# Moving the cross-attention normalise and the value bias from VectorE to GpSimd, with a ScalarE copy out of PSUM

## The chip, the cores and the metric

One core of a Trainium2 chip. The metric is the device time of one launch in microseconds. A core has five engines that run beside each other: TensorE (PE; its weight loads are shown as PEld), VectorE (DVE), ScalarE (ACT), GpSimd (POOL) and SyncE (SP), which here only issues DMAs (its queue is SPq). Each takes its instructions in the order in which they are written, and waits on semaphores for the others.

## The reference

For 16 batches of 128 tokens with 256 channels, a gated cross-attention block is followed by a gated causal block:

```python
x = x + jnp.tanh(g_xattn[0]) * _L0_xattn_ref(_layernorm(x, axis=-1), ctx_2048, mask, mask, Wq, bq, Wk, bk, Wv, bv)
x = x + jnp.tanh(g_ffn[0]) * _L0_ffn_ref(_layernorm(x, axis=-1), W_gate, W_qkv)
```

The cross block takes the 128 tokens as its channel axis, so the projections mix tokens:

```python
q = jnp.einsum('oc,bct->bot', Wq, target) + bq[None, :, None]
k = jnp.einsum('oc,bcs->bos', Wk, source) + bk[None, :, None]
v = jnp.einsum('oc,bcs->bos', Wv, source) + bv[None, :, None]
dot = jnp.einsum('bhdt,bhds->bhts', q, k) / math.sqrt(HEAD_DIM)      # 16 heads of 8
dot = mask * dot - (1.0 - mask) * NEG
out = jnp.einsum('bhts,bhds->bhdt', jax.nn.softmax(dot, axis=-1) * mask, v)
```

The second block is a causal attention whose keys and values are those of the head that a gate picks for each token. The change concerns two steps of the first block: the layer normalisation `(x - mean) / sqrt(var + eps)` ahead of the query projection, and the `+ bv` of the values.

## The kernel before

All of `x` lies in SBUF as `xs`. The program of each engine is written out by hand as a series of cross steps (s = -3 to 17) and then causal steps (1 to 16; the first few of a pipeline's start run inside the last cross steps). One cross step has an inner loop of 16 heads, h = 0 to 15, and works on several batches at once: it takes the row maxima of the scores of batch s+1 (`max_scores` on TensorE, L592, and a reduction on VectorE, L1068), the exponentials and value products of batch s (`exp_scores` L618, the exponential on ScalarE L860, `value_product` L633; these lag 11 heads, so that head 0 of batch s is taken at h = 11), the outputs of batch s-2, and it lets one new batch in, batch s+4 (`entering`; in steps -3 to -1 batches 0, 1, and then 2 and 3 together). Where one batch enters in step s the order of its work is:

- VectorE takes the moments of its rows (`moments`, three parts), GpSimd raises the variance to the power -0.5 (`inverse_std`, L453), VectorE writes the normalised rows `xn` (`normalise`, L1013) at h = 3.
- TensorE projects q and k at h = 6 (`project_qk`, L573 and L574) into PSUM bank `BANK_C`; ScalarE copies them out with the bias (`qk_raw`) at h = 6 and 7.
- TensorE projects v into the same bank at h = 9 (`project_v`, L580), once q and k are out; VectorE adds the bias `bv` on the way out of PSUM at h = 10 (`v_sum`, L1095). The next use of the bank waits for that (semaphore `v_added`).
- q and k are split into three bf16 levels, which keeps the float32 products exact enough: GpSimd multiplies by the mask (`qk_f`, L487); ScalarE copies to bf16 (the high level, h = 10 and 11); GpSimd subtracts it (the first remainder `qk_rest`, L491); ScalarE copies that (the middle level, h = 13 and 14); GpSimd subtracts again (the last remainder, L509, which is the low level). Between the two remainders GpSimd writes the values into `v_cols` with four products (L504), for which it needs `v_sum`.
- SyncE writes the levels to HBM as soon as the last remainder is there (`write_levels`, six DMAs), loads them back in another arrangement (`load_stack`), and loads the context and mask of a later batch (`load_inputs`). All of it goes through one queue in this order: `load_max`, `write_levels` and `load_stack`, `load_inputs`, and in step -1 the weights of the second block (`wqkv_rows`, `wgate_rows`). In step 0 TensorE waits for those at h = 4 (`turn_ffn_weights`, L667).

On GpSimd, step -3 also fills `v_cols` (`fill_values`) and step -1 makes the causal masks (`fill_causal`). At h = 15 ScalarE copies the value products of the batch before out of PSUM (`pv_out`); the value product at h = 0 of the next step waits for that. PSUM banks for the maxima: three in turn; for the exponentials: two.

Of the kernel before, what the change touches and what calls it, by code (L numbers as in the profile page):

```python
# [26 lines left out]
ALU = mybir.AluOpType  # L27
# [3 lines left out]
P = 128  # L31
# [18 lines left out]
DMA = 16  # L50
# [47 lines left out]
def flamingo_kernel(nc, x, ctx_in, mask, g_xattn, g_ffn, Wq, bq, Wk, bk, Wv, bv, W_gate, W_qkv, out):  # L98
    B, T, C = x.shape
# [3 lines left out]
    PT = C // P  # L103
# [15 lines left out]
    with ExitStack() as stack:  # L119
# [102 lines left out]
        S = {}  # L222
        for name in (

            "weights_in x_first x_second x_rest bias_in gates_in bv_in maskrow_in mask_in qkv_in "

            "const_ready pool_chain dve_chain fill_ready ones_in causal_ready w_transposed w_copied "
            "wf_transposed wf_copied "
            "bias_ordered bias_mm bias_copied tanh_done aug_ready maskT_mm maskcol_ready aug_written vcols_zero vcols_ready "

            "norm_stats rstd_ready xn_ready qk_mm v_mm qk_copied v_added qk_masked qk_high qk_resid qk_mid qk_low v_ready "
            "scores_max max_taken max_split maxT_mm maxT_copied scores_exp exp_done pv_done pv_copied "
            "outT_mm attn_normed attnT_mm x_updated "

            "f_stats f_rstd f_xn f_xnT_mm f_xnT f_kv_mm f_gq_mm f_logit f_gate_e f_selected f_q_copied f_q_high f_q_resid f_q_mid "
            "f_q_low f_kT_in f_kT_mm f_kT f_scores_max f_max_taken f_max_split f_maxT_mm f_maxT_copied f_scores_exp "
            "f_exp_done f_masked f_pv_done f_pv_copied f_outT_mm f_y_ready f_out_ready"
        ).split():
            S[name] = sem(name)
# [200 lines left out]
        def _(pool):  # L440
# [13 lines left out]

            def fill_values():
# [20 lines left out]
            def cross_step(s):  # L476
# [6 lines left out]
                for new, _ in entering(s):  # L483
                    levels = qk_levels[:, new.slot()]
# [9 lines left out]
                    pool.wait_ge(S["v_added"], new.times(1, 1))  # L494
                    if new.c == 0:
                        pool.wait_ge(S["maskcol_ready"], 1)

# [49 lines left out]
        def _(pe):  # L547
# [19 lines left out]
            def project_qk(b, turned):  # L567
# [4 lines left out]
                reached(pe, S["v_added"], b, 1)  # L572
# [25 lines left out]
            def turn_max(b):  # L598
# [3 lines left out]
                pe.wait_ge(S["v_added"], min(b.c + 4, B))  # L602
# [225 lines left out]
        def _(act):  # L828
# [11 lines left out]
            def cross_step(s):  # L840
# [11 lines left out]
                for h in range(H):  # L852
# [28 lines left out]
                    for new, off in entering(s):  # L881
# [8 lines left out]
                        n = h - 10 - off  # L890
                        if n in (0, 1):
# [70 lines left out]
        def _(dve):  # L962
# [73 lines left out]
            def cross_step(s):  # L1036
# [7 lines left out]
                def moments_part(part, b, mark=None):  # L1044
                    i = b.slot()
                    return moments(part, b, stats[:, i, :], meanvar[:, i, :], rstd[:, i, :], S["norm_stats"], mark)
# [18 lines left out]
                for h in range(H):  # L1065
# [19 lines left out]
                    for new, off in entering(s):  # L1085
                        if h == max(0, 3 + off):
                            dve.wait_ge(S["rstd_ready"], new.times(1, 1))
                            reached(dve, S["qk_mm"], new, 1)
                            normalise(new, xn, meanvar[:, new.slot(), :], rstd[:, new.slot(), :], S["xn_ready"])
                        if h == 10 + off:  # L1090
                            if new.c == 0:
                                dve.wait_ge(S["bv_in"], DMA)
                            dve.wait_ge(S["v_mm"], new.times(1, 1))
                            reached(dve, S["v_ready"], new, 1)
                            v.tensor_tensor(v_sum[:, :, :],  # L1095
                                            psum[:, BANK_C, 0:PT * P].rearrange("p (t o) -> p t o", t=PT),
                                            bv_all[:, :].unsqueeze(1).to_broadcast([P, PT, P]), ALU.add)\
                                .then_inc(S["v_added"], 1)
# [174 lines left out]
```

## Time and profile before

| what | value |
| --- | --- |
| three runs | 480.37, 483.80, 483.17 us (median 483.17) |
| the profiled execution | 482.32 us, of which the span in the profile is 480.6 us |
| busy share of the span | PE 79%, DVE 76%, ACT 56%, POOL 36% |
| mean granted TensorE clock | 0.951 of full |
| chain that ended last, by engine | PE 38%, DVE 27%, ACT 9%, DMA 9%, issue 7%, POOL 5%, SPq 4% |
| data moved | 47.06 MB, 98 GB/s over the span |

How to read it: the busy share says how long an engine had an instruction in work, not whether others waited for it. The chain of waits goes back from the last instruction to what released it, and names the engines on which the end depended. The first 64 us are the entry of batches 0 to 3 with the loads, the time from there to about 250 us is twelve cross steps that let one batch in each, and from about 316 us on only causal steps run.

### The profile page before, as it was taken

How to read it: one execution, taken by the hardware profiler on the slowest of the kernel's cores; microseconds unless marked ns; L12 is line 12 of the kernel's file. 1: busy time of each engine (PE TensorE's matmuls, PEld its weight loads, DVE VectorE, ACT ScalarE, POOL GpSimd, SP SyncE). 2: the span in 40 equal slices, each digit the busy share in tenths (PEclk: the TensorE clock that was granted, in tenths of full speed). 3: DMA queues.
4: the chain of work that ended last, by engine and by line, in shares of the span. 5: the costliest groups of instructions: out<-in, count | busy, mean ns of one | idle time of the engine just before them, and what ended most of it. 6: DMA issues, size and time to landing. Idle time of an engine off the chain costs nothing.

```text
span 480.6 us, 9285 instructions
## 1 busy us (share of the span) xinstructions
PE 381.6 (79%) x3206; PEld 178.7 (37%) x3206; DVE 363.9 (76%) x939; ACT 267.2 (56%) x620; POOL 171.5 (36%) x298
## 2 busy tenths in 40 slices
PE   3335459889888899888987779987999989989865
PEld 2222033334333334333432233444445445445431
DVE  7214719899989997899988872267999999999951
ACT  2301126787768785778766756454555555545432
POOL 6823304342334332333210001113555555555433
PEclk9999999999989997899989999799999999999965
DMA  3389850775446753477535302202233233223200
GB/s 113 112 164 194 163 157 1 164 147 122 119 109 163 164 131 83 118 165 150 116 82 111 71 4 51 50 1 52 51 94 93 62 90 94 63 70 100 79 14 32
DMA packets 61792, 47.06 MB, mean 98 GB/s; under 512 B 19784, under 2 KB 57114, under 8 KB 61746
## 3 DMA queue, kind: packets, MB, share of 16 engines
q1 hardware_dynamic: 61746, 46.47, 41.3%
q8 instruction: 26, 0.43, 0.4%
q14 instruction: 20, 0.16, 0.1%
HBM read 27.84 MB, written 17.92 MB: 95 GB/s over the span
## 4 chain that ended last, share of the span: by engine, by line
PE 38%; DVE 27%; ACT 9%; DMA 9%; issue 7%; POOL 5%; SPq 4%; POOLq 0%; DVEq 0%; ACTq 0%
PE psum L633 10%; DVE neg_max_f L1168 8%; PE psum L592 8%; DMA stacks<-aug_pairs 5%; ACT probs L860 3%; PE psum L618 3%; POOL qk_rest L491 3%; ACT qk_levels L830 3%; DVE kv_one L1235 3%; PE psum L650 2%; DVE kv_sel L1229 2%; DVE neg_max L1068 2%; PE psum L573 2%; DVE kf_rows L1140 2%; DMA wgate_rows<-in_L_ffn_W_gate 2%
## 5 line engine op out<-in xcount | busy, mean ns | idle before, releaser
L1068 DVE TENSOR_REDUCE neg_max<-psum 128x2 f32<-128x512 f32 x256 | 166.4, 684 | 53.7 <-PE psum L592 52.8
L860 ACT ACTIVATE probs<-psum 128x512 f32<-128x512 f32 x256 | 144.6, 595 | 44.7 <-PE psum L618 42.1
L592 PE MATMUL psum<-stacks 54*128 54x256 bf16 x512 | 97.2, 295 | 33.3 <-DMA stacks<-aug_pairs 22.6
L618 PE MATMUL psum<-stacks 57*128 57x256 bf16 x512 | 95.2, 284 | 0.7
L633 PE MATMUL psum<-probs,v_cols 128*32 128x256 f32 x1024 | 85.4, 407 | 6.5 <-ACT pv_out L830 6.5
L592 PEld LDWEIGHTS psum<-stacks 54*128 54x128 bf16 x512 | 33.0, 97 | 101.2 <-DVE neg_max L1068 48.4
L1168 DVE TENSOR_REDUCE neg_max_f<-psum 128x4 f32<-128x512 f32 x64 | 43.6, 688 | 11.5 <-PE psum L764 11.5
L487 POOL TENSOR_TENSOR qk_f<-qk_raw,mask_all 128x512 f32<-128x512 f32 x16 | 20.3, 1269 | 85.1 <-ACT qk_raw L830 82.4
L521 POOL TENSOR_SCALAR_AFFINE_SELECT probs_f<-probs_f 128x512 f32<-128x512 f32 x64 | 40.8, 649 | 23.2 <-ACT probs_f L926 20.4
L926 ACT ACTIVATE probs_f<-psum 128x512 f32<-128x512 f32 x64 | 36.3, 595 | 6.3 <-PE psum L779 5.2
L830 ACT ACTIVATE qk_raw<-psum,bias_col 128x256 f32<-128x256 f32 x32 | 14.7, 470 | 37.9 <-PE psum L574 37.9
L453 POOL TENSOR_TENSOR rstd_f<-rstd_f,half_power 128x1 f32<-128x1 f32 x16 | 8.8, 550 | 74.6 <-DVE rstd_f L1010 74.6
L618 PEld LDWEIGHTS psum<-stacks 57*128 57x128 bf16 x512 | 31.1, 96 | 10.0 <-ACT probs L860 5.4
L728 PE MATMUL psum<-wfT,xnT 128*128 128x512 f32 x64 | 34.4, 663 | 0.4 <-DVE kv_sel L1229 0.4
L633 PEld LDWEIGHTS psum<-probs,v_cols 128*32 128x32 f32 x1024 | 21.1, 110 | 35.3 <-issue 25.9
L779 PE MATMUL psum<-qf_stack,kf_stack 99*128 99x512 bf16 x64 | 26.0, 411 | 2.4 <-DMA qf_stack<-maxf_rows 1.6
L760 PE MATMUL psum<-causal_bf,ident_bf 128*128 128x512 bf16 x64 | 25.7, 402 | 2.5 <-ACT kf_stack L830 1.2
L491 POOL TENSOR_TENSOR qk_rest<-qk_f,qk_levels 128x512 f32<-128x512 f32 x16 | 18.5, 1155 | 24.4 <-ACT qk_levels L830 24.4
L764 PE MATMUL psum<-kf_stack,qf_stack 96*128 96x128 bf16 x256 | 25.8, 224 | 0.0
L764 PEld LDWEIGHTS psum<-kf_stack,qf_stack 96*128 96x128 bf16 x256 | 20.6, 100 | 10.9 <-issue 1.9
L573 PE MATMUL psum<-xn,wT 128*128 128x256 f32 x32 | 13.7, 518 | 13.0 <-DMA mask_all<-in_mask_Bx1x_fk 5.7
L532 POOL TENSOR_TENSOR qf_rest<-qf_f,qf_lev 128x256 f32<-128x256 f32 x16 | 10.8, 674 | 29.7 <-ACT qf_lev L830 29.7
(130 smaller groups left out, 607.6 us busy)
## 6 DMA issues: line engine op xcount, KB each, us to landing
stacks<-pairs SPq DMA_DIRECT2D x32, 384.0 KB
pairs<-qk_levels SPq DMA_DIRECT2D x32, 192.0 KB, 4.6
pairs<-qk_levels SPq DMA_DIRECT2D x32, 128.0 KB, 4.6
qf_levels<-qf_lev SPq DMA_DIRECT2D x32, 96.0 KB, 1.9
qf_stack<-qf_levels SPq DMA_DIRECT2D x16, 192.0 KB, 2.9
ctx<-in_ctx SPq DMA_DIRECT2D x16, 128.0 KB, 4.4
mask_all<-in_mask_Bx1x_fk SPq DMA_DIRECT2D x16, 128.0 KB, 4.3
pairs<-qk_levels SPq DMA_DIRECT2D x32, 64.0 KB, 4.7
```

The source lines that it names most:

```text
L491: nc.gpsimd.tensor_tensor(qk_rest[:, :, :], qk_f[:, :, :], levels[:, :, 0, :], ALU.subtract)\
L521: nc.gpsimd.affine_select(out=part, in_=part, compare_op=ALU.is_ge, fill=0.0, base=0, pattern=[[0, GROUPS], [1, T]], channel_multiplier=-1)\
L592: last = mm(psum[:, bank_max[b.times(H, h) % len(bank_max)], t * C:(t + 1) * C], stacks[first:first + MAX_X, b.slot(RING), 0, h // 2, t * ...
L618: last = mm(psum[:, bank_exp[h % 2], t * C:(t + 1) * C], stacks[first:first + ROWS_X, b.slot(RING), 1, h // 2, t * P:(t + 1) * P], stacks[ ...
L633: last = mm(psum[j * 32:(j + 1) * 32, BANK_PV, region * C:(region + 1) * C], v_cols[:, b.slot(V_RING), t, GROUPS * quad + j, :], probs[:, ...
L728: last = mm(psum[:, BANK_A, :], xnT[:, c, :], wfT[:, c, C:3 * C], start=(c == 0), stop=(c == PT - 1))
L764: last = mm(psum[:, bank, j * T:(j + 1) * T], qf_stack[0:MAX_ROW, b.slot(RING), GROUPS * n + j, :], kf_stack[0:MAX_ROW, b.slot(RING), :], ...
L830: return nc.scalar.activation(dst, src, function, bias=bias, scale=scale)
L860: nc.scalar.activation(probs[:, quad % 2, j, :], psum[:, bank_exp[e % 2], :], ACT.Exp)\
L926: nc.scalar.activation(probs_f[:, s.slot(), n * BANK:(n + 1) * BANK], psum[:, bank_exp[n % 2], :], ACT.Exp).then_inc(S["f_exp_done"], 1)
L1068: v.tensor_reduce(out=neg_max[:, nxt.slot(), h % 2, h // 2 * PT:(h // 2 + 1) * PT], in_=psum[:, bank_max[nxt.times(H, h) % len(bank_max)], ...
L1168: v.tensor_reduce(out=neg_max_f[:, n * GROUPS:(n + 1) * GROUPS], in_=psum[:, bank_max_f[n % 2], :] .rearrange("p (h t) -> p h t", h=GROUPS ...
```

## The change

GpSimd takes over the normalisation of the cross block: it stands behind `inverse_std` and the fills of steps -3 and -1, and ahead of `qk_f`. The value bias is split: ScalarE copies the projection out of PSUM into `v_sum` at h = 10, ahead of the high copies, and GpSimd adds `bv` to it in place between the first remainder and the products, and waits for its own add (`v_biased`). Those who waited for `v_added` now wait for the copy (`v_copied`), which frees the PSUM bank. VectorE loses both instructions and gets one wait: the second part of the moments waits until the normalise of two batches before has read that slot.

```diff
@@ GpSimd
+            def normalise(b, dst, mv, r, signal):
+                nc.gpsimd.tensor_scalar(dst[:, :], xs[:, b.index, :], mv[:, 0:1], r[:, 1:2], ALU.subtract, ALU.mult)\
+                    .then_inc(signal, 1)
...
                     fill_values()
                 if s.c == -1:
                     fill_causal()
+                for new, _ in entering(s):
+                    pool.wait_ge(S["rstd_ready"], new.times(1, 1))
+                    reached(pool, S["qk_mm"], new, 1)
+                    normalise(new, xn, meanvar[:, new.slot(), :], rstd[:, new.slot(), :], S["xn_ready"])
                 for new, _ in entering(s):
...
-                    pool.wait_ge(S["v_added"], new.times(1, 1))
+                    pool.wait_ge(S["v_copied"], new.times(1, 1))
                     if new.c == 0:
+                        pool.wait_ge(S["bv_in"], DMA)
                         pool.wait_ge(S["maskcol_ready"], 1)
+                    nc.gpsimd.tensor_tensor(v_sum[:, :, :], v_sum[:, :, :],
+                                            bv_all[:, :].unsqueeze(1).to_broadcast([P, PT, P]), ALU.add)\
+                        .then_inc(S["v_biased"], 1)
+                    pool.wait_ge(S["v_biased"], new.times(1, 1))
@@ TensorE
-                reached(pe, S["v_added"], b, 1)
+                reached(pe, S["v_copied"], b, 1)
...
-                pe.wait_ge(S["v_added"], min(b.c + 4, B))
+                pe.wait_ge(S["v_copied"], min(b.c + 4, B))
@@ ScalarE
                         n = h - 10 - off
+                        if n == 0:
+                            act.wait_ge(S["v_mm"], new.times(1, 1))
+                            reached(act, S["v_ready"], new, 1)
+                            copy(v_sum[:, :, :], psum[:, BANK_C, 0:PT * P].rearrange("p (t o) -> p t o", t=PT))\
+                                .then_inc(S["v_copied"], 1)
@@ VectorE
                     i = b.slot()
+                    if part == 1:
+                        reached(dve, S["xn_ready"], b, 1, -1)
...
-                    for new, off in entering(s):
-                        if h == max(0, 3 + off):
-                            dve.wait_ge(S["rstd_ready"], new.times(1, 1))
-                            reached(dve, S["qk_mm"], new, 1)
-                            normalise(new, xn, meanvar[:, new.slot(), :], rstd[:, new.slot(), :], S["xn_ready"])
-                        if h == 10 + off:
-                            if new.c == 0:
-                                dve.wait_ge(S["bv_in"], DMA)
-                            dve.wait_ge(S["v_mm"], new.times(1, 1))
-                            reached(dve, S["v_ready"], new, 1)
-                            v.tensor_tensor(v_sum[:, :, :],
-                                            psum[:, BANK_C, 0:PT * P].rearrange("p (t o) -> p t o", t=PT),
-                                            bv_all[:, :].unsqueeze(1).to_broadcast([P, PT, P]), ALU.add)\
-                                .then_inc(S["v_added"], 1)
```

How the order of the instructions moves. GpSimd in steps -3 and -2 before, from the inverse deviations of batches 0 and 1 to the last remainder of batch 1:

```order
L453 TENSOR_TENSOR rstd<-rstd,half_power 128x1 x2
L456 MEMSET v_cols 128x3072
L461 MEMSET v_cols 128x4x4 x10
L487 TENSOR_TENSOR qk_f<-qk_raw,mask_all 128x512
L491 TENSOR_TENSOR qk_rest<-qk_f,qk_levels 128x512
L504 TENSOR_TENSOR v_cols<-v_sum,mask_col 128x2x4x8 x4
L509 TENSOR_TENSOR qk_levels<-qk_rest,qk_levels 128x2x256
L453 TENSOR_TENSOR rstd<-rstd,half_power 128x1
L487 TENSOR_TENSOR qk_f<-qk_raw,mask_all 128x512
L491 TENSOR_TENSOR qk_rest<-qk_f,qk_levels 128x512
L504 TENSOR_TENSOR v_cols<-v_sum,mask_col 128x2x4x8 x4
L509 TENSOR_TENSOR qk_levels<-qk_rest,qk_levels 128x2x256
```

The same place now (line numbers are those of the changed program):

```order
L465 MEMSET v_cols 128x4x4 x10
L456 TENSOR_SCALAR xn<-xs,meanvar,rstd 128x256
L495 TENSOR_TENSOR qk_f<-qk_raw,mask_all 128x512
L499 TENSOR_TENSOR qk_rest<-qk_f,qk_levels 128x512
L506 TENSOR_TENSOR v_sum<-v_sum,bv_all 128x256
L517 TENSOR_TENSOR v_cols<-v_sum,mask_col 128x2x4x8 x4
L522 TENSOR_TENSOR qk_levels<-qk_rest,qk_levels 128x2x256
L453 TENSOR_TENSOR rstd<-rstd,half_power 128x1
L456 TENSOR_SCALAR xn<-xs,meanvar,rstd 128x256
L495 TENSOR_TENSOR qk_f<-qk_raw,mask_all 128x512
L499 TENSOR_TENSOR qk_rest<-qk_f,qk_levels 128x512
L506 TENSOR_TENSOR v_sum<-v_sum,bv_all 128x256
```

The normalise of batch 0 (`xn`) stands behind the fills of `v_cols`, that of batch 1 behind the last remainder of batch 0, and the bias add (`v_sum`) stands ahead of the products and so of the last remainder.

ScalarE in a cross step from the second `qk_raw` (h = 7) to `pv_out` (h = 15), before; the rows of `probs` are the exponentials:

```order
L830 ACTIVATE qk_raw<-psum,bias_col 128x256
L860 ACTIVATE probs<-psum 128x512 x3
L830 ACTIVATE qk_levels<-qk_f 128x256
L860 ACTIVATE probs<-psum 128x512
L830 ACTIVATE qk_levels<-qk_f 128x256
L860 ACTIVATE probs<-psum 128x512 x2
L830 ACTIVATE qk_levels<-qk_rest 128x256
L860 ACTIVATE probs<-psum 128x512
L830 ACTIVATE qk_levels<-qk_rest 128x256
L860 ACTIVATE probs<-psum 128x512
L830 ACTIVATE pv_out<-psum 128x512
```

The same place now:

```order
L843 ACTIVATE qk_raw<-psum,bias_col 128x256
L873 ACTIVATE probs<-psum 128x512 x3
L843 ACTIVATE v_sum<-psum 128x256
L843 ACTIVATE qk_levels<-qk_f 128x256
L873 ACTIVATE probs<-psum 128x512
L843 ACTIVATE qk_levels<-qk_f 128x256
L873 ACTIVATE probs<-psum 128x512 x2
L843 ACTIVATE qk_levels<-qk_rest 128x256
L873 ACTIVATE probs<-psum 128x512
L843 ACTIVATE qk_levels<-qk_rest 128x256
L873 ACTIVATE probs<-psum 128x512
L843 ACTIVATE pv_out<-psum 128x512
```

One copy of 128x256 is added ahead of the two high copies; nothing else on ScalarE moves.

## Rows read from the trace of the kernel before

**Rows 1.** The page, busy time of each engine over the span

```profile
PE 381.6 (79%) x3206; PEld 178.7 (37%) x3206; DVE 363.9 (76%) x939; ACT 267.2 (56%) x620; POOL 171.5 (36%) x298
```

**Rows 2.** Busy time by stretch, one cross step: stretch, length, engines, clock, DMA

```profile
157.70:172.08 14.38, 12.63 (x144) 5.43 (x144) 13.50 (x31) 11.25 (x25) 5.14 (x8) 1.00 0.61 137
```

**Rows 3.** The chain of waits in that step: start, us, what

```profile
162.43 0.60 ACT probs L860
...
163.41 1.17 POOL qk_rest L491
...
166.92 0.64 PE psum L633 x8
```

**Rows 4.** Timeline of ScalarE, step 0 and that step: start, us, instruction, [idle before]

```profile
74.77 0.60 ACT L860 ACTIVATE probs<-psum 128x512 f32<-128x512 f32 x1 [0.43 <-PE psum L618]
...
162.03 0.41 ACT L830 ACTIVATE qk_levels<-qk_f 128x256 bf16<-128x256 f32 x1
...
162.93 0.41 ACT L830 ACTIVATE qk_levels<-qk_f 128x256 bf16<-128x256 f32 x1
163.23 1.07 ACT L860 ACTIVATE probs<-psum 128x512 f32<-128x512 f32 x2
```

**Rows 5.** Waits in that step: us in total, times, longest

```profile
DVE neg_max L1068 <- PE psum L592: 0.8, 3, 0.3
```

**Rows 6.** Timeline of VectorE, step 0 and that step

```profile
79.67 0.17 DVE L998 TENSOR_TENSOR max_rest<-neg_max,max_levels 128x32 f32<-128x32 f32 x1
...
162.11 0.41 DVE L1095 TENSOR_TENSOR v_sum<-psum,bv_all 128x256 f32<-128x256 f32 x1
162.44 2.63 DVE L1068 TENSOR_REDUCE neg_max<-psum 128x2 f32<-128x512 f32 x4
...
166.44 0.87 DVE L998 TENSOR_TENSOR max_rest<-neg_max,max_levels 128x32 f32<-128x32 f32 x1
```

**Rows 7.** Groups by line: form, count, busy us, mean ns, idle before

```profile
L521 POOL TENSOR_SCALAR_AFFINE_SELECT probs_f<-probs_f 128x512 f32<-128x512 f32 x64 | 40.8, 649 | 23.2 <-ACT probs_f L926 20.4
...
L504 POOL TENSOR_TENSOR v_cols<-v_sum,mask_col 128x64 f32<-128x64 f32 x64 | 16.7, 293 | 5.9 <-PE psum L633 5.9
...
L532 POOL TENSOR_TENSOR qf_rest<-qf_f,qf_lev 128x256 f32<-128x256 f32 x16 | 10.8, 674 | 29.7 <-ACT qf_lev L830 29.7
...
L453 POOL TENSOR_TENSOR rstd<-rstd,half_power 128x1 f32<-128x1 f32 x16 | 8.8, 549 | 29.4 <-DVE rstd L1010 29.3
...
L830 ACT ACTIVATE xnT<-psum 128x256 f32<-128x256 f32 x16 | 6.1, 383 | 14.6 <-PE psum L721 14.6
```

**Rows 8.** Timeline of the entry, all engines and SyncE's queue

```profile
6.02 2.62 DVE L1013 TENSOR_SCALAR xn<-xs,meanvar,rstd 128x256 f32<-128x256 f32 x1
...
8.56 0.55 POOL L461 MEMSET v_cols<- 128x16 f32 x10
...
14.15 1.04 DVE L1013 TENSOR_SCALAR xn<-xs,meanvar,rstd 128x256 f32<-128x256 f32 x1
...
16.06 1.15 POOL L509 TENSOR_TENSOR qk_levels<-qk_rest,qk_levels 128x512 bf16<-128x512 f32 x1
...
17.23 1.44 SPq L340 DMA_DIRECT2D pairs<-qk_levels  x3
...
21.59 0.33 SPq L356 DMA_DIRECT2D stacks<-pairs  x1
...
22.48 1.15 POOL L509 TENSOR_TENSOR qk_levels<-qk_rest,qk_levels 128x512 bf16<-128x512 f32 x1
...
24.62 1.49 SPq L340 DMA_DIRECT2D pairs<-qk_levels  x3
...
33.38 0.33 SPq L356 DMA_DIRECT2D stacks<-pairs  x1
...
43.00 1.19 PE L573 MATMUL psum<-xn,wT 128*128 128x256 f32 x2 [5.71 <-DMA mask_all<-in_mask_Bx1x_fk]
...
64.32 2.79 PE L667 MATMUL psum<-ident,wqkv_rows 128*128 128x128 f32 x12 [8.55 <-DMA wgate_rows<-in_L_ffn_W_gate]
```

More of the change, by code:

```diff
@@ L229, in flamingo_kernel @@
             "bias_ordered bias_mm bias_copied tanh_done aug_ready maskT_mm maskcol_ready aug_written vcols_zero vcols_ready "
-            "norm_stats rstd_ready xn_ready qk_mm v_mm qk_copied v_added qk_masked qk_high qk_resid qk_mid qk_low v_ready "
+            "norm_stats rstd_ready xn_ready qk_mm v_mm qk_copied v_copied v_biased qk_masked qk_high qk_resid qk_mid qk_low v_ready "
             "scores_max max_taken max_split maxT_mm maxT_copied scores_exp exp_done pv_done pv_copied "
```

## The prediction

> **What bounds the kernel now.** I read the busy shares first [rows 1]: VectorE at 76% and TensorE at 79% are close together, so a share decides nothing; the change takes 32 instructions from the second of two busy engines. The program has three stretches: the entry of batches 0 to 3 (to about 64 us), the cross steps, which hold everything that is moved from batch 4 on, and the causal steps, which the change does not touch. So I cut the time by steps and took one of the cross steps [rows 2]: 14.38 us long, VectorE busy for 13.50 of it, TensorE for 12.63, ScalarE for 11.25, GpSimd for 5.14. VectorE looks like the bound at 94%. The chain of waits says something else [rows 3]: from the projection at 157.70 on it is TensorE matmuls back to back; at 162.43 it leaves for ScalarE's exponential, passes GpSimd's first remainder (`qk_rest`, 163.41, 1.17 us), comes back over ScalarE's bf16 copies and exponentials to `pv_out`, and only then TensorE goes on with the value product at 166.92. VectorE is not on it. That agrees with the waits of this step: VectorE itself waited 0.8 us for scores of TensorE [rows 5], so it keeps up.
>
> So a cross step is TensorE work for h = 0 to 10, and then some 4.5 us in which ScalarE, in its written order, sets the pace (exponential, two high copies, two exponentials, two middle copies, two exponentials, `pv_out`). ScalarE's rows of that stretch [rows 4] have almost no gaps. The entry has a bound of its own: the last thing that holds it up is the landing of the feed-forward weights, for which TensorE waits 8.55 us until 64.32 [rows 8]. Those loads stand in SyncE's queue behind the levels and the stack of batch 2, these behind the inputs of batch 3, and these behind the levels and the stack of batch 1. The entry is therefore a chain of DMAs that GpSimd's last remainder of batch 1 (22.48, 1.15 us) starts.
>
> **The change, part by part.**
>
> *Taken from VectorE.* One normalise and one bias add a batch, 0.41 us as a duration for the add [rows 6], and I count the normalise alike; the instruction behind the add starts 0.33 later (162.11 to 162.44). Since VectorE waits for TensorE in the step and is not on the chain, I count this as nothing. What it would be worth if that is wrong is the first rival.
>
> *Added to ScalarE: the copy of the values out of PSUM.* It stands at h = 10, ahead of the high copies. Its matmul is done by then (it is issued ahead of the h = 10 scores, for which ScalarE has waited), so it costs ScalarE time and no wait. The nearest row is a copy of 128x256 from PSUM, 383 ns [rows 7]. Instructions on ScalarE follow each other about 0.11 us before the end of the one ahead: the high copy that starts at 162.93 is 0.41 long and the next exponential starts at 163.23 [rows 4], so it occupies 0.30. I take 0.30 for the new copy too (bounds 0.27, which is 0.383 less 0.11, and 0.38). Not all of it shows: the exponential at 162.43 waited for TensorE, and ScalarE was free at 162.03 + 0.30 = 162.33. So 0.30 - 0.10 = 0.20 us a step reaches `pv_out`, and with it TensorE (bounds 0.17 and 0.28; nothing in this stretch can make it less than 0, since no instruction of it is shortened). Twelve steps bring in batches 4 to 15. In the first the exponential waited 0.43 us for TensorE (74.77 [rows 4]), which hides it. 11 x 0.20 = **2.2 us** (1.9 to 3.1).
>
> *Added to GpSimd in a cross step.* The normalise sits behind the inverse deviation at the start of the step, the bias add between the first remainder and the four products. The middle copies on ScalarE need the first remainder only, which is ahead of the add; the last remainder comes some 0.4 us later, but its level writes are issued by SyncE a step later. GpSimd is busy 5.14 of 14.38 us [rows 2]. I cost both at 0 in the cross steps; the cover is those 9 us of idle time and the step's delay in SyncE's queue. Durations, for the entry: the add of 128x256 with two inputs 0.67 us (`qf_rest` [rows 7]), and 0.07 to hand over to the products, since these wait for it; the normalise has one streamed input and lies between half of a 128x512 select (0.649/2 = 0.32) and that 0.67; I take 0.5.
>
> *The entry.* Here GpSimd is in the path, and the order puts the normalise behind work that VectorE's normalise did not wait for.
> 1. Batch 0: VectorE's normalise ended at 6.02 + 2.62 = 8.64. GpSimd's stands behind the fills of `v_cols`, which end at 8.56 + 0.55 = 9.11; with 0.5 it ends about 9.65: 1.0 later.
> 2. On its way the batch gets 0.3 us of ScalarE's copy ahead of the high copies, and 0.75 us of bias add ahead of the products and the last remainder. That remainder ended at 16.06 + 1.15 = 17.21; now 17.2 + 2.05 = 19.25.
> 3. Batch 1: VectorE's normalise ended at 15.19 (14.15 + 1.04 [rows 8]), beside GpSimd's work on batch 0. Now it stands behind all of that and one inverse deviation (0.55 [rows 7]): 19.25 + 0.6 + 0.55 = 20.4 with the hand-overs, 5.2 later. With 0.3 and 0.75 on the way again the last remainder of batch 1 ends 6.3 later, at 23.63 + 6.3 = 29.9.
> 4. The level writes of batch 1 were issued from 24.62 and landed at 33.38, 8.76 us, as they were queued behind the stack loads of batch 0 (from 21.59). Those of batch 0 landed 21.59 - 17.23 = 4.36 us after issue, with nothing ahead. Issued at 29.9 they land at 34.3 with the queue empty, at 38.7 if they take as long as before: 0.9 to 5.3 us later. The stack loads of batch 0 move too (by 2.05) but now have no level writes among them, so the queue should be nearly empty at 30. I take **1.7**, near the lower end.
> 5. From there each link waits for the one before: stack of batch 1, inputs of batch 3, its projection (TensorE waited 5.71 us for that landing until 43.00 [rows 8]), ScalarE's copies in their order, levels and stack of batch 2, weights at 64.32. So 1.7 arrives at 64.32 undiminished. Batch 2's own normalise and batch 3's are hidden under these DMA waits.
>
> *The new wait in VectorE's moments* (for the normalise two batches before, which used the same slot) is for something done steps earlier; 0.
>
> *The shared port.* A row first: VectorE's first normalise took 2.62 us and ended at 8.64 when GpSimd's large fill (before the ten small ones of [rows 8]) ended at about 8.5; `max_rest` took 0.87 us in the step and 0.17 at 79.67 [rows 6], and it ended with GpSimd's last remainder. So the two engines shut each other out. The Trainium skill, page "SBUF — State Buffer", section "Who interferes with whom", has this as an exclusive lock of a shared port pair, held for a whole instruction, which a two-input VectorE instruction contends for with GpSimd's reads; by it work moved to GpSimd comes back in part as blocked time on VectorE. The trace agrees as far as those two rows go. In the sum this is 0, because VectorE has its 0.8 us of waiting and the 0.65 us it is relieved of as cover; beyond that it is the third rival.
>
> *Sum.* 1.7 + 2.2 = 3.9. The profiled execution took 482.32 us, so 486.2 of its kind; it is 0.85 below the median of the three runs (483.17), so I predict 487.0 for the median.
>
> **The rivals.**
> - *VectorE is the bound after all* (94% of the step; TensorE's weight loads wait for VectorE's maxima in the waits). Then each of 11 steps loses about 0.8 us of VectorE work, 9 us, and the entry's 1.7 stays: 483.2 - 7.3 = 476. Against it: the chain and the 0.8 us VectorE waits. 0.07.
> - *It is all hidden*: the level writes of batch 1 land hardly later than before, as they were queue-bound, and the copy fits in ScalarE's gaps: 483 to 484. For it: a wait of 8.55 us in the entry, whose chain I have from one execution. Against: ScalarE has no gap in that stretch but 0.1. 0.15.
> - *Slower through the port*: VectorE is shut out from the first remainder's end to the last one's: bias 0.67, four products 4 x 0.26 (a mean of 0.293 each, overlapping [rows 7]), last remainder 1.15: 2.9 instead of the 0.7 it loses now, 2.2 more. It decides from 1.45 us on, the cover above: 0.75 x 11 = 8.3, which takes the place of ScalarE's 2.2; with 1.7: 483.2 + 10 = 493. Against: VectorE's reductions read PSUM and show no such stretch. 0.08.
> - *The whole delay of the entry arrives* (step 4 at its upper end): 5.3 + 2.2 = 7.5: 490.7. For it: six writes into a queue that is full until about 31. 0.15.
>
> **How the numbers follow.** The forecast, 487.0, has 0.55; its own range is 485 to 489.5 (0.9 + 1.9, and 3 + 3.1). The runs of one kernel spread from 480.37 to 483.80, so a measurement tells about 1%, 4.8 us, from no change. Slower by over 1% takes the two slower rivals and a quarter of the forecast: 0.15 + 0.08 + 0.14, less a little for the upper rival's low end: 0.36. Faster by over 1% is the first rival, 0.07. The rest, 0.57, is within 1%. The range reaches from all hidden to the full entry delay, 482.5 to 491.5, and leaves out the fast rival and the port.
>
> **What would show it.** Right: an undisturbed cross step of about 14.6 us (14.38 before) with the chain still through ScalarE and GpSimd's first remainder; a normalise on GpSimd that starts at about 9.1 us; batch 1's level writes issued near 30; the weights' wait ending near 66; VectorE waiting more for TensorE in each step, not less. Wrong: a cross step shorter than 14.38 (VectorE was the bound); a step over 14.8 with TensorE waiting for `max_levels` or `neg_max` (the port); a normalise on GpSimd of over 1 us; the weights' wait ending at 64.3 or beyond 68.

## The result, and the profile after

The changed kernel takes 491.11 us (median of 4 runs, 489.73 to 492.93) beside 481.77 for the kernel before (4 runs, 479.73 to 483.80): ratio 1.0196, 95% interval 1.0129 to 1.0264. A second comparison, told below, gave 1.0165 (1.0102 to 1.0229). So it is slower by some 7 to 9 us; 491.11 lies just inside the upper end of the range predicted, 491.5. The ratios compare fast executions alone, while the medians of the experiments include slower ones (three of e1's four, two of e2's ten and one of e4's ten, among them the profiled ones of e1 and e2). The profiled execution of the changed kernel took 492.93 us, with a span of 491.2.

The busy shares of the page [rows 1]: VectorE falls from 76% to 73%, ScalarE's time rises by 4 us and GpSimd's by 31.6.

```profile
PE 386.5 (79%) x3206; PEld 180.4 (37%) x3206; DVE 358.8 (73%) x907; ACT 271.2 (55%) x636; POOL 203.1 (41%) x330
```

31.6 us is more than the change was priced at. The groups by line show why: the bias add (L506) takes 0.73 us, near the 0.67 assumed, but the normalise (L456) takes 1.24, where 0.5 was assumed.

```profile
L456 POOL TENSOR_SCALAR xn<-xs,meanvar,rstd 128x256 f32<-128x256 f32 x16 | 19.9, 1242 | 3.7 <-PE psum L587 2.3
...
L506 POOL TENSOR_TENSOR v_sum<-v_sum,bv_all 128x256 f32<-128x256 f32 x16 | 11.7, 728 | 0.0
```

The entry, as GpSimd's timeline and SyncE's queue show it (answers to [rows 8]; start, us, instruction):

```profile
9.18 1.47 POOL L456 TENSOR_SCALAR xn<-xs,meanvar,rstd 128x256 f32<-128x256 f32 x1
...
17.17 0.72 POOL L506 TENSOR_TENSOR v_sum<-v_sum,bv_all 128x256 f32<-128x256 f32 x1
...
18.97 1.15 POOL L522 TENSOR_TENSOR qk_levels<-qk_rest,qk_levels 128x512 bf16<-128x512 f32 x1
20.08 0.57 POOL L453 TENSOR_TENSOR rstd<-rstd,half_power 128x1 f32<-128x1 f32 x1
20.64 1.24 POOL L456 TENSOR_SCALAR xn<-xs,meanvar,rstd 128x256 f32<-128x256 f32 x1
...
30.18 1.15 POOL L522 TENSOR_TENSOR qk_levels<-qk_rest,qk_levels 128x512 bf16<-128x512 f32 x1
...
31.36 1.45 SPq L340 DMA_DIRECT2D pairs<-qk_levels  x3
...
36.17 0.32 SPq L356 DMA_DIRECT2D stacks<-pairs  x1
...
46.17 1.19 PE L586 MATMUL psum<-xn,wT 128*128 128x256 f32 x2 [6.06 <-issue]
...
67.73 2.79 PE L680 MATMUL psum<-ident,wqkv_rows 128*128 128x128 f32 x12 [9.04 <-DMA wgate_rows<-in_L_ffn_W_gate]
```

Batch 1's last remainder ends at 31.33 (23.63 before), its level writes land 4.81 us after issue at 36.17 (33.38 before: +2.79), the projection of batch 3 starts 3.17 later, and TensorE's wait for the weights ends at 67.73: 3.41 us later than before.

A cross step by windows (stretch, length, busy time of PE, PEld, DVE, ACT, POOL, granted clock, DMA share, GB/s): a stretch of one step's length, and the step from the projection at 147.77 to the next:

```profile
135.86:150.56 14.70, 12.71 (x145) 5.44 (x143) 13.52 (x29) 11.52 (x26) 7.07 (x11) 1.00 0.61 135
147.77:163.77 16.00, 14.15 (x147) 5.89 (x143) 13.92 (x30) 11.40 (x26) 7.08 (x10) 0.89 0.55 123
```

At a granted clock of 1.00 (2.4 GHz) the step is 14.70 us, 0.32 more than the 14.38 of [rows 2]. The second row is a step that lies partly at the lower level, 1.2 GHz, with 0.89 as its mean; such steps stand among the others in every profile of this study, those of the kernel before too (15.7 to 16.9 us there), behind steps in which TensorE was as busy as in any. From here on "a step" is one at 1.00.

The chain of the step from 133.07 to 147.77 (start, us, what) shows where the 0.32 lies:

```profile
134.81 0.60 ACT probs L873
...
135.86 1.29 POOL qk_f L495
...
137.48 0.09 ACT v_sum L843
...
139.03 1.17 POOL qk_rest L499
...
141.91 0.50 ACT pv_out L843
142.41 0.14 issue
142.55 0.64 PE psum L646 x8
...
144.13 0.69 DVE neg_max L1088
144.82 0.06 DVE rstd L1028
144.88 0.60 DVE neg_max L1088
145.48 0.28 DVE recip L1039
145.76 0.02 issue
145.78 0.44 DVE recip_g L1043
146.22 0.61 DVE neg_max L1088
146.83 0.05 issue
146.88 0.28 PE psum L605
...
147.84 0.41 PE psum L586
```

From ScalarE's copy (`v_sum`) down to `pv_out` it is the chain of [rows 3] with that copy in it. Ahead of the copy it now passes ScalarE and GpSimd's `qk_f` from 134.81 on, where the chain before stays with TensorE until 162.43; but nothing is late there, as the copy starts 4.34 us after the projection (133.14), and in its place the first high copy started 4.33 after it before (157.70 to 162.03). Behind the value product the chain before was TensorE's matmuls alone, 5.16 us from 166.92 [rows 3] to the next projection at 172.08. Here it passes VectorE and takes 5.29 us, 142.55 to 147.84. From the projection to the value product it takes 9.41 us (from 133.14), against 9.22 (157.70 to 166.92). So 0.18 to 0.19 us come from ScalarE and 0.13 from VectorE. What VectorE met there, by its timeline and below it GpSimd's:

```profile
142.06 1.10 DVE L1016 TENSOR_TENSOR max_rest<-neg_max,max_levels 128x32 f32<-128x32 f32 x1
...
145.78 0.44 DVE L1043 TENSOR_TENSOR recip_g<-recip,mask_gate 128x32 f32<-128x32 f32 x1
...
141.96 1.16 POOL L522 TENSOR_TENSOR qk_levels<-qk_rest,qk_levels 128x512 bf16<-128x512 f32 x1
...
145.63 1.23 POOL L456 TENSOR_SCALAR xn<-xs,meanvar,rstd 128x256 f32<-128x256 f32 x1
```

`recip_g`, an instruction of 32 columns, takes 0.44 us while GpSimd normalises; where GpSimd is idle it takes 0.19 (run e6: 171.66). It ends at 146.22, 0.64 us before the normalise's row does. `max_rest` ends with GpSimd's last remainder as in [rows 6], at 1.10 us instead of 0.87.

So the theory to be tested has three prices: **entry 3.4 us; ScalarE's copy 0.18 us a step; VectorE shut out by GpSimd's normalise 0.13 us a step**; 3.4 + 11 x 0.32 = 6.9 us. The rivals: the step is longer by ScalarE alone or by the shut-out alone; the entry is late through the copy and the add, not the normalise.

### The profile page after: what moved, and what is told of

Read it like the earlier page. It is cut to its first block, busy times and chain, and to the rows that moved or that the text cites. A ratio compares the mean times of both kernels' runs of the same rounds, so it can differ in the third digit from the quotient of the medians.

```text
span 491.2 us, 9315 instructions
## 1 busy us (share of the span) xinstructions
PE 386.5 (79%) x3206; PEld 180.4 (37%) x3206; DVE 358.8 (73%) x907; ACT 271.2 (55%) x636; POOL 203.1 (41%) x330
## 4 chain that ended last, share of the span: by engine, by line
PE 30%; DVE 28%; ACT 12%; POOL 11%; issue 7%; DMA 7%; SPq 3%; POOLq 0%; ACTq 0%; DVEq 0%
DVE neg_max_f L1174 8%; PE psum L646 7%; PE psum L605 5%; ACT probs L873 4%; DMA stacks<-aug_pairs 4%; ACT qk_levels L843 4%; POOL qk_rest L499 3%; POOL qk_f L495 3%; DVE neg_max L1088 3%; DVE kv_one L1241 3%; PE psum L663 2%; PE psum L586 2%; PE psum L631 2%; DVE kv_sel L1235 2%; DVE kf_rows L1146 2%
## 5 line engine op out<-in xcount | busy, mean ns | idle before, releaser
L646 PE MATMUL psum<-probs,v_cols 128*32 128x256 f32 x1024 | 86.5, 411 | 7.4 <-ACT pv_out L843 7.4
L773 PE MATMUL psum<-causal_bf,ident_bf 128*128 128x512 bf16 x64 | 25.7, 402 | 2.5 <-ACT kf_stack L843 1.2
```

Of the source, the lines that this page charges most:

```text
L646: last = mm(psum[j * 32:(j + 1) * 32, BANK_PV, region * C:(region + 1) * C], v_cols[:, b.slot(V_RING), t, GROUPS * quad + j, :], probs[:, ...
```

## The experiments

Where a profile stands for a run, its step and the end of the weights' wait are the evidence; the runs of one kernel spread by 1 to 2%, too wide for most of these prices. The end of the weights' wait itself differs by 0.65 us between two profiles of one kernel (65.15 and 64.50, e7 and e11); the step does not (14.01 in both). So the 3.41 is the price of one pair of profiles. Five profiles have the entry of the changed kernel (its own, e4, e5, e9 and e10: the wait ends at 66.95 to 67.82, mean 67.48) and four that of the kernel before (its own, e6, e7 and e11: 64.32 to 65.15, mean 64.62), which makes 2.9 us. The start of batch 1's stack loads varies less: 36.02 to 36.25 in the five and 33.09 to 33.38 in the four, by the means 2.9 us too.

**e1: the normalise alone.** Against the changed kernel, GpSimd's bias add and ScalarE's copy go, VectorE's add comes back:

```diff
@@ ScalarE
...
-                            copy(v_sum[:, :, :], psum[:, BANK_C, 0:PT * P].rearrange("p (t o) -> p t o", t=PT))\
...
@@ GpSimd
...
-                    nc.gpsimd.tensor_tensor(v_sum[:, :, :], v_sum[:, :, :],
...
@@ VectorE
+                        if h == 10 + off:
...
+                            v.tensor_tensor(v_sum[:, :, :],
+                                            psum[:, BANK_C, 0:PT * P].rearrange("p (t o) -> p t o", t=PT),
...
```

> Only the normalise goes to GpSimd; the bias add stays on VectorE, reading PSUM, and ScalarE makes no copy of the values. Theory (three prices: GpSimd's 1.23 us normalise in the entry, 0.18 us a step of ScalarE's copy, 0.13 us a step of VectorE shut out by GpSimd): an undisturbed cross step of 14.38 + 0.13 = 14.51 us; the last remainder of batch 1 about 2.1 us earlier than in the changed kernel (29.2), the weights' wait ending near 65; in all 2 to 3 us over the kernel before. Rival 1 (the step is lengthened by the shut-out alone, ScalarE's copy is hidden): the step stays near 14.70. Rival 2 (the step is lengthened by ScalarE's copy alone): 14.38.

Measured: step 14.52 us, the weights' wait ends at 66.72 (2.40 late), `recip_g` 0.44 as in the changed kernel. 485.42 us in 4 runs from 476.35 to 488.57, beside 482.76, a spread too wide to show 2 or 3 us. The step is as the theory has it, and neither rival gives it (windows, then VectorE's timeline). Batch 1's last remainder ends at 29.24, as expected, but the weights' wait ends 1.7 us later than the 65 expected.

```profile
101.29:115.81 14.52, 12.63 (x148) 5.41 (x144) 13.42 (x31) 11.44 (x25) 6.37 (x9) 1.00 0.63 136
```

```profile
113.82 0.44 DVE L1033 TENSOR_TENSOR recip_g<-recip,mask_gate 128x32 f32<-128x32 f32 x1
```

**e2: the bias alone.** The normalise goes back to VectorE at h = 3:

```diff
@@ GpSimd
...
-                    normalise(new, xn, meanvar[:, new.slot(), :], rstd[:, new.slot(), :], S["xn_ready"])
@@ VectorE
...
+                        if h == max(0, 3 + off):
...
+                            normalise(new, xn, meanvar[:, new.slot(), :], rstd[:, new.slot(), :], S["xn_ready"])
```

> Only the value bias goes: ScalarE's copy and GpSimd's add; the normalise stays on VectorE. Theory: step 14.38 + 0.18 = 14.56; recip_g back to 0.19 us; last remainder of batch 1 near 25.7 (two batches with 0.26 + 0.72 + 0.07 each behind 23.63), so that its level writes still wait for the loads ahead of them, and the weights' wait ending between 64.3 and 66; in all 2 to 4 us over the kernel before. Rival 1 (shut-out alone, and it comes from the normalise): step 14.38. Rival 3 (the entry's delay comes from the copy and the add, not from the normalise): the wait ends near 67.7.

Measured: step 14.56, the weights' wait ends at 65.77 (1.45 late). VectorE's timeline shows `recip_g` at its old length:

```profile
161.38 0.19 DVE L1039 TENSOR_TENSOR recip_g<-recip,mask_gate 128x32 f32<-128x32 f32 x1
```

So ScalarE's copy costs its 0.18 with `recip_g` unhindered, and 0.14 + 0.18 of the two runs make the 0.32 of the change. The entry's two parts, 2.40 and 1.45, do not add up to 3.41, but they are ends of a wait that varies by 0.65 us. At the start of batch 1's stack loads, 33.38 before and 36.17 in the changed kernel, they nearly do: 1.75 us late in e1 and 0.87 in e2 (in this order), of 2.79.

```profile
35.13 0.32 SPq L356 DMA_DIRECT2D stacks<-pairs  x1
...
34.25 0.33 SPq L356 DMA_DIRECT2D stacks<-pairs  x1
```

Batch 1's last remainder ends at 24.77 instead of the 25.7 expected. The time is a miss: 490.93 us (10 runs, ratio 1.0133, 1.0083 to 1.0182), 6 us over before by the ratio and 8 by the medians, where the prices make 1.45 + 2.0 = 3.4. In its profile, which is of the longest of the ten executions (494.89 us), six of the ten steps between the projections of batches 5 and 15 have a mean granted clock of 0.89 or less, four of them like the second row here:

```profile
148.68:163.24 14.56, 12.71 (x148) 5.47 (x144) 13.05 (x29) 11.41 (x26) 5.81 (x9) 1.00 0.60 136
...
177.79:194.78 16.99, 15.19 (x148) 6.13 (x144) 14.61 (x33) 11.33 (x26) 5.82 (x9) 0.80 0.52 118
```

**e3: the entry's normalise back on VectorE** (batches 0 to 3; later ones as changed):

```diff
@@ GpSimd
                 for new, _ in entering(s):
+                    if new.c < 4:
+                        continue
...
@@ VectorE
...
+                        if new.c < 4 and h == max(0, 3 + off):
...
```

> The changed kernel, with the normalise of batches 0 to 3 back on VectorE; batches 4 to 15 as changed. Theory: the step stays at 14.70, the weights' wait ends between 64.3 and 66 in place of 67.73, so 2 to 3.4 us under the changed kernel. Rival 3 (the entry's delay comes from the copy and the add): the wait ends near 67.7 and the time is that of the changed kernel.

Measured: step 14.68, the wait ends at 66.10, 1.63 us before that of the changed kernel; 488.51 us (10 runs, ratio 1.0131, 1.0093 to 1.0169). The wait ends 0.1 us past the 64.3 to 66 expected. Batch 1's stack loads start at 34.32, 1.85 us before those of the changed kernel: two thirds of the 2.79 are the normalise's there, as in e1, and one third is that of the copy and the add.

**e4: ScalarE's copy behind `pv_out`**, and GpSimd's last remainder ahead of add and products, in steps 0 to 11:

```diff
-                        if n == 0:
+                        if n == 0 and s.c < 0:
                             act.wait_ge(S["v_mm"], new.times(1, 1))
...
+                    if h == 15 and s.c >= 0:
...
+                            copy(v_sum[:, :, :], psum[:, BANK_C, 0:PT * P].rearrange("p (t o) -> p t o", t=PT))\
...
```

> The changed kernel, with ScalarE's copy of the values put behind pv_out in steps 0 to 11, and GpSimd's add and products behind its last remainder. Theory: the step is 14.70 - 0.18 = 14.52, the entry as in the changed kernel (67.7), 2 us under it in all. Rival 1 (shut-out alone): the step stays near 14.70. If ScalarE's copy delays the next step's first exponentials there instead, the step also stays near 14.70, but with TensorE waiting for exponentials at its start.

Measured: step 14.74, the wait ends at 67.33; 485.98 us (10 runs, ratio 1.0060, 1.0018 to 1.0102). The step misses the theory's 14.52, and is near the 14.70 of rival 1, but not for either reason offered. ScalarE's part was shorter by its 0.18: from the projection (131.71) to the value product it takes 9.23 us, against 9.41 in the changed kernel. Behind the value product the step takes 5.51 us instead of 5.29: the last remainder, now earlier, met another instruction of VectorE, a cast that takes 0.18 us in e1:

```profile
140.94 0.64 PE L651 MATMUL psum<-probs,v_cols 128*32 128x256 f32 x8 [0.49 <-ACT pv_out L848]
...
140.03 1.06 DVE L1025 CAST max_levels<-neg_max 128x32 bf16<-128x32 f32 x1
...
139.90 1.15 POOL L504 TENSOR_TENSOR qk_levels<-qk_rest,qk_levels 128x512 bf16<-128x512 f32 x1 [1.31 <-ACT qk_levels L848]
```

What ScalarE gave was lost to the shut-out. And the time, 3.2 us over before, is less than the prices (3.0 + 11 x 0.36 = 7.0), as that of e2 is more.

**e5: GpSimd's normalise cut to 2 columns** for batches 4 to 15:

```diff
+                part = slice(0, C if b.c < 4 else 2)
+                nc.gpsimd.tensor_scalar(dst[:, part], xs[:, b.index, part], mv[:, 0:1], r[:, 1:2], ALU.subtract, ALU.mult)\
```

> The changed kernel, in which GpSimd's normalise of batches 4 to 15 covers 2 of the 256 columns; the other 254 are left out, batches 0 to 3 are whole. Theory (GpSimd's 1.23 us normalise shuts VectorE out of recip_g, and that costs 0.13 us a step): recip_g back to 0.19 us, TensorE's 0.2 us wait for neg_max gone, an undisturbed step of 14.70 - 0.13 = 14.57 us; the weights' wait ends at 67.7 as in the changed kernel. Rival (the step is longer by ScalarE's copy alone, the shut-out is covered): 14.70.

Measured: step 14.56, `recip_g` 0.21, no wait of TensorE for `neg_max`; the weights' wait ends at 66.95, 0.8 ahead of the changed kernel, which is little more than that wait varies by. One execution took 488.17 us. The normalise now takes 0.38 us, and `recip_g` ends with it:

```profile
129.35 0.38 POOL L457 TENSOR_SCALAR xn<-xs,meanvar,rstd 128x2 f32<-128x2 f32 x1
...
129.52 0.21 DVE L1044 TENSOR_TENSOR recip_g<-recip,mask_gate 128x32 f32<-128x32 f32 x1
```

This shows the 0.13 to be the normalise's, and its duration to be what matters. The rival's 14.70 is out.

**e6: VectorE relieved, with nothing given away**: the kernel before, VectorE's normalise of batches 4 to 15 cut to the same 2 columns.

> The kernel before, in which VectorE's normalise of batches 4 to 15 covers 2 of the 256 columns; the other 254 are left out. Nothing is given to another engine. Theory (VectorE does not set the pace of a cross step, so its relief is worth 0): step 14.38 us as before, weights' wait 64.3. Rival (VectorE is the bound): the 0.35 us that the short form saves is seen, step 14.03.

Measured: step 14.39, the wait ends at 64.50; one execution took 484.69 us. The relief is smaller than was meant: two columns still take VectorE 0.28 us, where the whole normalise takes 0.40, so the short form saves 0.13 us and not 0.35. (The 13.14 us of VectorE in the row below are not to be set beside the 13.50 of [rows 2]: this stretch counts 30 of its instructions, that one 31.) The step does not move, where the rival would make 14.25 of so much. The larger test is e2: there VectorE gives away the add of 0.41 us, and the step only grows.

```profile
159.13:173.52 14.39, 12.63 (x148) 5.44 (x144) 13.14 (x30) 11.25 (x25) 5.15 (x8) 1.00 0.65 137
```

```profile
172.38 0.28 DVE L1014 TENSOR_SCALAR xn<-xs,meanvar,rstd 128x2 f32<-128x2 f32 x1
```

**e7 and e11: ScalarE's middle copies a step later** (from the kernel before; ScalarE is what the theory says to relieve). GpSimd's last remainder follows them into the next step, behind the inverse deviation:

```diff
-                        if n in (0, 1):
+                        if n in (0, 1) and s.c < 0:
                             if n == 0:
                                 act.wait_ge(S["qk_resid"], new.times(1, 1))
...
+                    if h in (4, 5) and s.c >= 1:
+                        for new, _ in entering(before):
+                            act.wait_ge(S["qk_resid"], new.times(1, 1))
+                            copy(qk_levels[:, new.slot(), h - 4, 1, :], qk_rest[:, h - 4, :]).then_inc(S["qk_mid"], 1)
...
```

> The kernel before, with ScalarE's two middle copies of batches 4 to 15 moved from h = 13 and 14 to h = 4 and 5 of the next step, where ScalarE waits for TensorE, and GpSimd's last remainder behind them, out of the way of VectorE's max_rest. All is computed. Theory (ScalarE's written order sets the pace from h = 10 to pv_out): 2 x 0.30 us less in that stretch, a step of 14.38 - 0.6 = 13.8 us, 11 x 0.6 = 6.6 us less in all, about 476 us. Rivals: the landing of the stack's DMA, for which TensorE waits 0.7 us just ahead of pv_out, takes over: 14.1 to 14.4; the last remainder, now late, delays the level writes (issued 2.3 us behind it by the trace of before) and the step stays at 14.38 or grows.

> The kernel before with the two middle copies late, once more: undisturbed steps of 14.01 us, 11 x 0.37 = 4 us less than before, ratio near 0.99.

Measured: step 14.01 in both; 476.53 us (4 runs, ratio 0.9871, 0.9796 to 0.9946) and again 476.14 (6 runs, ratio 0.9853, 0.9802 to 0.9904). This is faster than both kernels, than the one before by 1.3 to 1.5%; 11 x 0.37 = 4.1 us of that are the step's, and the rest stays open. The step gains 0.37, not 0.60: its window row and TensorE's waits in it show what is late next.

```profile
145.00:159.01 14.01, 12.63 (x147) 5.44 (x143) 12.80 (x32) 11.37 (x26) 5.19 (x8) 1.00 0.60 142
```

```profile
PE psum L599 <- DVE neg_max L1079: 0.7, 1, 0.7
PE psum L599 <- ACT probs L867: 0.4, 1, 0.4
PE psum L640 <- ACT pv_out L837: 0.2, 1, 0.2
```

The gain lies where the theory has it: the value product comes 8.86 us after the projection (145.07 to 153.93) instead of 9.22. The wait for `pv_out` is down to 0.2 from 0.6, but still ends last there. Nearly as late are VectorE's maximum, for which TensorE waits 0.7 us just ahead of it, and TensorE's own scores, for which ScalarE's last exponential ahead of `pv_out` now waits:

```profile
152.70 0.60 ACT L867 ACTIVATE probs<-psum 128x512 f32<-128x512 f32 x1 [0.31 <-PE psum L625]
```

**e8: the same, with the bias of the changed kernel.**

> As the run before it in this call (middle copies of batches 4 to 15 late), and the bias as in the changed kernel (ScalarE's copy and GpSimd's add), the normalise on VectorE. All is computed. Theory: ScalarE sets the pace, so its copy costs 0.18 here too, step 13.8 + 0.18 = 13.98 us, entry 1.5 us over before: about 480 us. Rival (with ScalarE's stretch shorter, VectorE is the bound, and being relieved of the 0.41 us add pays): a step shorter than in the run with the late copies alone.

Measured: step 14.18, that is 14.01 + 0.17; 479.84 us (10 runs, ratio 0.9961, 0.9915 to 1.0007). The level, 13.98, missed with that of e7; ScalarE's price came out again, and the add taken from VectorE paid nothing here either.

**e10: the changed kernel again, and e9: the changed kernel with the late middle copies** (GpSimd's last remainder behind the next normalise).

> The changed kernel itself once more, beside the kernel before. Theory: entry 3.4 us and 11 steps of 0.32 make 7 us, so a ratio near 1.0145, and a profile with 14.70 us in undisturbed steps and the weights' wait near 67.7; the other 2 us of the first comparison are from the granted clock of those runs. Rival: they belong to the change, and the ratio is 1.02 again.

> The changed kernel with the two middle copies of batches 4 to 15 at h = 4 and 5 of the next step and GpSimd's last remainder behind the next normalise. All is computed. Theory: the prices add up: 14.01 + 0.17 (ScalarE's copy) + 0.13 (normalise against recip_g) = 14.31 us a step, the weights' wait at 67.7; in all 3.4 - 11 x 0.07 = 2.6 us over the kernel before. Rival (the shut-out was covered once ScalarE's stretch is shorter): 14.18; other rival (the last remainder holds up VectorE elsewhere): over 14.4.

e10: 489.91 us (6 runs) beside 482.37, ratio 1.0165 (1.0102 to 1.0229); steps of 14.68 to 14.69, the wait ends at 67.82. That is 7.5 us, beside the 6.9 of the three prices; but the interval still holds the 1.0196 of the first comparison. e9: step 14.32, where the prices add up to 14.31; the wait ends at 67.55; 484.00 us (10 runs, ratio 1.0050, 1.0009 to 1.0091).

```profile
160.89:175.21 14.32, 12.71 (x148) 5.43 (x144) 12.59 (x30) 11.42 (x26) 7.10 (x11) 1.00 0.66 138
```

## Why the prediction was right or wrong, point by point

The kernel is slower, as forecast, and the time lies in the range; but the change was put at 3.9 us and measured at 9.3 and 7.5. That 491.11 stays under the range's 491.5 is in part luck: that end was set by the rival of a full queue, which did not come about, and the forecast's own range of 485 to 489.5 (486.0 to 489.3 by the terms given for it) does not hold it. Two steps of the sum failed, a duration that was mis-sized and a cover that did not hold; they explain some 2.5 us of what is missing, and the rest stays open.

- **VectorE's relief is worth 0**: borne out, for 0.13 us in e6 and for the 0.41 us of the add in e2 and e8.
- **ScalarE's copy, 0.20 us a step**: 0.18 in the changed kernel and in e2, 0.17 in e8 over e7. The copy takes 0.38 us and occupies 0.27 (137.48 to 137.75), as bounded.
- **The normalise on GpSimd, 0.5 us** (bounds 0.32 and 0.67): wrong, 1.24. It has one streamed input, and the bound above was taken from an instruction with two; here two columns of it take 0.38 us and 256 take 1.24, more than the two-input add of the same size (0.73). The prediction had put "a normalise on GpSimd of over 1 us" among the signs of an error, and that is the sign that appeared. The Trainium skill, page "GPSIMD Engine Reference", section "4.1 Engine selection", calls one-input work there roughly line-rate; this instruction took 1.24 us where VectorE, not held up, took 0.40 (e2), so the page and the measurement differ, and the measurement decides.
- **The entry, 1.7 us**: 3.41 in this pair of profiles, 2.9 by the means of five and four. The working held apart from that duration: 29.9 for the end of batch 1's last remainder, with two normalises longer by 0.97 and 0.74 (1.47 and 1.24 instead of 0.5), makes 31.6, and it ended at 31.33. The writes landed 4.81 us after issue, so the queue was nearly empty, as taken. That explains +2.79 at the stack of batch 1. "Arrives undiminished" held: the means of the end of the wait are 2.9 us apart as well, and the 0.62 that this pair adds behind the stack is no more than that end varies by. The rival "the whole delay arrives" gave a nearer number, 490.7, by a queue that was full; it was not.
- **The shared port, 0**: wrong by 0.13 to 0.14 us a step, 1.5 us in all. The mechanism was seen; the cover was not where it was needed. Of VectorE's 0.8 us of waiting [rows 5], 0.47 lie ahead of the value product (159.33 and 165.28 in the trace before); the 0.28 behind it (168.51) are used up by the longer `max_rest`: the first maximum behind the value product starts 1.58 us after it now and 1.59 before. `recip_g` comes next, with no wait behind it, and the maximum that follows ends 4.27 us after the value product instead of 4.03; TensorE, which took up its scores 4.20 us after it before, now does at 4.33. The normalise taken from VectorE stood behind that maximum, so its relief comes too late for it. A step's sum of slack was spent as if it could be used anywhere in the step. The rival's own price, 0.75 a step, was too high: the add and the four products hold up nothing (e2 has them and loses 0.18, all of it ahead of the value product, where ScalarE's copy is: 9.40 us to it and 5.16 behind it). The Trainium skill, page "SBUF — State Buffer", section "Who interferes with whom", says which instructions can be shut out: VectorE's two-input ones with both operands in SBUF, and casts and copies where they run in a mode that takes both of its SBUF ports, and not reductions. The traces agree with it: `recip_g` and `max_rest` (0.44, 1.10 us) and in e4 the cast (1.06), while `neg_max` keeps its 0.68. That the lock is held for a whole instruction, as the prediction had it, fits `max_rest` (its end 143.16, the last remainder's 143.12) and the cast (141.09 and 141.05), but not `recip_g`, which ends 0.64 us before the normalise does; why, no run here shows.
- **The new wait in VectorE's moments, 0**: right; no such wait stands in the traces of the step.

With the measured prices the sum is 2.9 + 2.0 + 1.5 = 6.4 instead of 3.9 (6.9 with the entry of the one pair). What stays open is the rest: 1 to 3 us in the two comparisons, and in the experiments it goes both ways, as e2 is 3 to 5 us above its prices and e4 some 4 below. The profiles give it no fixed place. Batch 15's projection, behind which the change touches only the end of one step, is 6.5 us late in the changed kernel (233.41 before, 239.87), near the prices, and the other 4.1 us of the spans' 10.6 lie behind it, at a mean granted clock of 0.91 instead of 0.93; in e10 the two parts are 8.3 and 1.5. The mean granted clock over the runs goes with it (0.925 for e2, 0.955 for e4, near 0.94 for the kernel before), but why one order of work is granted more than another no run here tells, so this is not put down to the change.

## What to carry to other kernels

Price an instruction that moves to another engine from a row of the same form on that engine; where there is none, bounds from other forms are guesses, and the range should say so. Slack has a place: a wait of 0.8 us covers only what stands ahead of it on the same chain. And before work is taken from the engine with the highest share, follow the chain to the one whose written order sets the pace: two copies moved out of ScalarE's stretch, with the remainder behind them, gained 0.37 us a step, and 0.41 us less work on VectorE (e2) gained nothing.

## What the runs showed that was not expected

GpSimd's normalise, subtract and multiply by a scalar of each partition, takes 1.24 us for 128x256 and 0.38 for 128x2. Small instructions of VectorE were held up by the GpSimd instruction that they met: a cast of 0.18 us took 1.06, to the end of the other's row, and `recip_g` of 0.19 took 0.44, which ended half way through the normalise's. The same normalise on VectorE takes 0.40 us for all 256 columns and still 0.28 for 2. And kernels whose steps at full clock differ by 1% were granted mean clocks that differ by 3%, over ten runs each.
